# Reciprocal weight sums spread over rows by TensorE with a constant, and one exponential moved in ScalarE's order

### What is the reference?

```python
x = layernorm(x + attn(x))                       # elu(k) + 1, elu(q) + 1: the features
q = (rmsnorm(x) @ wq.T).reshape(B, L, NH, HD)    # NH = 16 heads, HD = 16
attn = softmax(where(mask, q @ k * scale, -inf)) # over 64 context tokens
out = (attn @ v).reshape(B, L, C) @ wo.T
x = layernorm(x + sigmoid(x @ wg.T) * out)
x = layernorm(x + experts(x))
```

### What was edited?

VectorE no longer writes `rsum_w`. TensorE transposes the reciprocal sums as they are (two transposes into 16 rows of `M`'s second half), VectorE copies these 16 x 256 values to `rsum_t`, and TensorE multiplies them by a constant of zeros and ones (`spread`, 256 columns more in `consts`), in two products of 16 rows that write the same place as before. The transposes stand two score products earlier in TensorE's order, the spreading products stand behind the weighted values, and VectorE's copy stands behind `features`. On ScalarE, in rounds that have both a batch a and a batch c, the features' exponential goes ahead of `exp_group(4)` and `exp_group(5)`. `last_batch` is as before.

```diff
@@ -74,7 +74,7 @@
 _at = 0
 for _n, _w in (("cos", T), ("sin", T), ("ident", P), ("head_of_row", HC), ("xhead_of_row", HC),
                ("half_of_row", 2), ("key", NT), ("place_of_row", NH), ("later", P),
-               ("base_slot", E), ("slot_mark", P)):
+               ("base_slot", E), ("slot_mark", P), ("spread", NC * P)):
     CONST[_n] = slice(_at, _at + _w)
     _at += _w
 CONST_W = _at
@@ -118,6 +118,7 @@
         xk_f = carve([NC, B, MEM], of="middle")
         sgate = carve([NT, D], of="middle")
         rsum_w = carve([NT, NH, HD], of="middle")
+        rsum_t = rsum_w[0:NH].rearrange("p t h d -> p (t h d)")[:, 0:T]
         rsum_f = carve([NC, T], of="middle")
         assert taken["middle"] == MID * GU_W
         mix_b = carve([NT, NH, HD], of="middle")
@@ -315,7 +316,7 @@
             s2_mm=GRP, s2_exp=GRP, av_mm=GRP // 2, att_ev=2, att_mm=1, r_lin=4, r_att=2, mix=2, mixed=1, mixed_mm=1, mixed_ev=1, o_mm=1,
             res1=1, stats=4, mv=4, var=4, rstd=2, shift=4, x1=2, x1_mm=1, x1_ev=1,
             xq_mm=1, xq_ev=1, gate_mm=1, gate_th=2, kblk=2, x_mm=2, xmax=2, xsub=2, xexp=2,
-            xpt_mm=2, xpt_ev=2, xav_mm=2, rsum=NT + 2, rsum_mm=1, rsum_ev=1, xatt=1, xo_mm=1, ygate=1, res2=1,
+            xpt_mm=2, xpt_ev=2, xav_mm=2, rsum=NT + 2, rsum_mm=2, rsum_ev=1, xatt=1, xo_mm=1, ygate=1, res2=1,
             x2=2, x2_mm=1, x2_ev=1, lg_mm=1, lbias=2, eprob=2, top=2, tsum=2,
             left=2, wraw=1, wrow=2, sel=1, sel_sum=1, pos_mm=1, pval=3, eight=2, idx_slot=1, keycol=2,
             row_out=16, slotted=16 * NT * TOPK,
@@ -822,10 +823,12 @@
                     context_turned(1)
                 if c is not None:
                     high_part()
+                if c is not None and a is not None:
+                    features_exp()
                 if a is not None:
                     exp_group(4)
                     exp_group(5)
-                if c is not None:
+                if c is not None and a is None:
                     features_exp()
                 if a is not None:
                     exp_group(6)
@@ -1124,9 +1127,11 @@
                     if t == NT - 1:
                         need(dve, "rsum", b, NT)
                         nc.vector.reciprocal(rsum[:], rsum[:]).then_inc(S["rsum"], 1)
-                        need(dve, "rsum", b, NT + 1)
-                        nc.vector.tensor_scalar(rsum_w[:], rsum[:].unsqueeze(3).broadcast_to([P, NT, NH, HD]), 1.0, None, ALU.mult
-                                                ).then_inc(S["rsum"], 1)
+
+                def weight_sums_kept():
+
+                    need(dve, "rsum_mm", b, 1)
+                    nc.vector.tensor_copy(rsum_t, M[0:NH, 1, 0:T]).then_inc(S["rsum"], 1)
 
                 def context_out():
 
@@ -1262,6 +1267,8 @@
                         low_part()
                 if a is not None and b is None:
                     centred()
+                if b is not None:
+                    weight_sums_kept()
                 if a is not None:
                     memory_out()
                 if b is not None:
@@ -1709,12 +1716,17 @@
 
                 def weight_sums_turned():
 
-                    need(pe, "rsum", b)
+                    need(pe, "rsum", b, NT + 1)
                     need(pe, "xpt_ev", b)
                     for t in range(NT):
-                        for n in range(NC):
-                            i = nc.tensor.transpose(M[:, 1, n * T + t * P:n * T + (t + 1) * P],
-                                                    rsum_w[:, t, n * HC:(n + 1) * HC].rearrange("p h d -> p (h d)"), ident)
+                        i = nc.tensor.transpose(M[0:NH, 1, t * P:(t + 1) * P], rsum[:, t], ident)
+                    i.then_inc(S["rsum_mm"], 1)
+
+                def weight_sums_spread():
+
+                    need(pe, "rsum", b)
+                    for n in range(NC):
+                        i = mm(M[:, 1, n * T:(n + 1) * T], con[0:NH, CONST["spread"]][:, n * P:(n + 1) * P], rsum_t)
                     i.then_inc(S["rsum_mm"], 1)
 
                 def context_out():
@@ -1832,12 +1844,15 @@
                     second(4)
                     second(5)
                     weighted(1)
+                if b is not None:
+                    weight_sums_turned()
+                if a is not None:
                     second(6)
                     second(7)
                 if b is not None:
-                    weight_sums_turned()
                     context_weighted(0)
                     context_weighted(1)
+                    weight_sums_spread()
                 if a is not None:
                     weighted(2)
                 if b is not None:
@@ -2136,6 +2151,7 @@
     con[:, CONST["key"]] = 2 * (np.arange(NT) * P + p) - EMPTY
     con[:, CONST["later"]] = np.arange(P)[None, :] > p
     con[:, CONST["slot_mark"]] = SLOTS - np.arange(P)
+    con[:, CONST["spread"]] = p == np.arange(NC * P) // HD
     con[:, CONST["base_slot"]] = SLOTS - CAP * np.arange(E)
     a["consts"] = con
     con[:, CONST["place_of_row"]] = p % NH == np.arange(NH)
```

### What does the profiler show before the change?

One profiled execution on the slowest core, in us unless ns is written; L12 is line 12 of the kernel. 1 busy time (PEld: TensorE's weight loads), 2 busy tenths in 40 slices (PEclk: granted clock), 3 DMA queues, 4 the chain that ended last, 5 costly groups with the idle time before them and its releaser, 6 DMA issues.

```text
span 330.2 us, 5903 instructions
## 1 busy us (share of the span) xinstructions
PE 288.5 (87%) x1984; PEld 185.8 (56%) x1984; DVE 226.7 (69%) x531; ACT 150.0 (45%) x274; POOL 152.0 (46%) x161
## 2 busy tenths in 40 slices
PE   8787888899889998889979887778999989999794
PEld 4564555667457766467745554435545445547573
DVE  0759765498966899868993667676877577660275
ACT  3620584227954258833288243310234334862034
POOL 2003023500252763763745537877785478885000
PEclk9999999999999999999999999999999999999999
DMA  7779906399996231445931659829589988657993
GB/s 231 269 211 335 296 23 174 108 284 324 384 310 178 93 121 60 133 135 163 346 141 57 187 170 324 238 69 289 123 208 298 301 215 148 78 65 99 329 391 136
DMA packets 46559, 66.42 MB, mean 201 GB/s; under 512 B 5920, under 2 KB 32413, under 8 KB 46531
## 3 DMA queue, kind: packets, MB, share of 16 engines
q1 hardware_dynamic: 38560, 56.46, 54.9%
q0 software_dynamic: 7248, 9.07, 13.6%
q10 hardware_dynamic: 722, 0.53, 0.6%
HBM read 37.04 MB, written 27.97 MB: 197 GB/s over the span
## 4 chain that ended last, share of the span: by engine, by line
PE 41%; DVE 21%; issue 11%; DMA 11%; ACT 9%; POOL 5%; POOLq 1%; SPq 0%; DVEq 0%; ACTq 0%
PE O L1494 13%; PE M L1494 12%; DMA acc_d<-xp_t,idx_out 8%; DVE nmax L1062 7%; PE SB L1494 7%; PE SA L1494 4%; POOL xin_d L588 3%; ACT probs L719 2%; PE O L2019 2%; DMA early<-acc_d 2%; DMA early<-weights 1%; ACT early L719 1%; DVE xp L1055 1%; DVE early L1073 1%; DVE xmax L1053 1%
## 5 line engine op out<-in xcount | busy, mean ns | idle before, releaser
L588 POOL DMA_INDIRECT xin_d<-row,idx_slot x48 | 47.5, 989 | 26.4 <-issue 12.6
L683 POOL DMA_INDIRECT acc_d<-xp_t,idx_out x29 | 44.9, 1547 | 17.1 <-ACT xp_t L933 6.6
L1494 PE MATMUL M<-middle 128*128 128x256 f32 (+3 forms) x144 | 27.1, 369 | 4.3 <-DVE middle L1135 1.3
L1494 PE MATMUL M<-ones_sq 128*128 128x512 bf16 x89 | 24.9, 404 | 1.4 <-POOL mhalf L540 1.4
L1494 PEld LDWEIGHTS M<-middle 128*128 128x128 f32 (+1 forms) x144 | 19.4, 189 | 11.6 <-issue 5.5
L642 POOL TENSOR_TENSOR early<-early 128x1024 f32<-128x1024 f32 x3 | 6.4, 2141 | 38.2 <-ACT early L729 38.1
L1494 PE MATMUL SA<-early 96*128 96x256 bf16 (+1 forms) x128 | 19.4, 274 | 3.2 <-DVE nmax L1062 1.7
L1494 PE MATMUL SB<-early 96*128 96x256 bf16 (+1 forms) x128 | 19.3, 273 | 2.5 <-DVE middle L1008 0.6
L1062 DVE TENSOR_REDUCE nmax<-SB 128x4 f32<-128x1024 f32 x16 | 19.5, 1220 | 2.5 <-PE SB L1494 2.5
L1062 DVE TENSOR_REDUCE nmax<-SA 128x4 f32<-128x1024 f32 x16 | 19.5, 1218 | 2.3 <-PE SA L1494 2.3
L1494 PE MATMUL O<-middle,early 128*128 128x256 f32 (+1 forms) x96 | 20.2, 355 | 0.7 <-DVE middle L1102 0.6
(11 more groups left out here) (304 smaller groups left out, 670.6 us busy)
## 6 DMA issues: line engine op xcount, KB each, us to landing
acc_d<-zeros SPq DMA_DIRECT2D x3, 2048.0 KB, 16.3
early<-early SPq DMA_DIRECT2D x46, 128.0 KB
xin_d<-zeros SPq DMA_DIRECT2D x1, 5136.0 KB, 19.5
early<-acc_d SPq DMA_DIRECT2D x20, 256.0 KB, 6.1
early<-wgu SPq DMA_DIRECT2D x12, 384.0 KB, 7.5
middle<-wgu SPq DMA_DIRECT2D x12, 384.0 KB, 6.3
probs<-xin_d SPq DMA_DIRECT2D x20, 160.5 KB, 3.9
gu_sb<-wgu SPq DMA_DIRECT2D x8, 384.0 KB, 6.3
```

The source lines that it names most:

```text
L588: nc.gpsimd.indirect_dma_start(xin_d, bass.IndirectOffsetOnAxis(ap=idx[:, t, k:k + 1], axis=0), rows[:, t, 0:ROW], None, bounds_check=SLOT ...
L683: nc.gpsimd.indirect_dma_start(acc_d[p % CHAINS], bass.IndirectOffsetOnAxis(ap=idx_out[:, p:p + 1], axis=0), yw[:, p % YRING, :], None, bo ...
L1494: return nc.tensor.matmul(o, l, r, start=start, stop=stop)
```

### What were the times without the change?

| | |
|---|---|
| time, median of 3 runs | 331.07 us (330.95 to 331.3) |
| the profiled execution: its own time, its span | 332.29 us, 330.2 us |
| TensorE busy | 288.5 us, 87% |
| VectorE busy | 226.7 us, 69% |
| ScalarE busy | 150.0 us, 45% |
| GpSimd busy | 152.0 us, 46% |
| granted TensorE clock | 1.0, in all 40 slices full |
| chain that ended last, by engine | PE 41%, DVE 21%, issue 11%, DMA 11%, ACT 9%, POOL 5% |

### What was expected?

It took the chain of waits through weighted values, VectorE's L1135 and the output projection as the bound, TensorE nearly gapless. Plus 1.0, 0.5 and 0.2 gave plus 1.7 us; taken slightly down, 332.6 us, range 330.7 to 334.1.

### Faster or slower?

New time over old: 1.0093, so slower.

The changed kernel took 334.71 us (median of five runs, 333.41 to 335.15), the kernel before 331.1 us on the same chip (five runs, 330.95 to 332.21). The ratio is 1.0093, with a 95% interval of 1.0063 to 1.0124: slower by 2 to 4 us. The profiled execution took 334.88 us, with a span of 332.8 us.

A forecast was written before the change was run, and what follows sets the result against it.

The forecast's parts named there:

- What releases the multiplication decides, and VectorE's removed work does not: Three rounds carrying a previous batch: the wait releasing VectorE's L1135 sets the time; VectorE's removed 0.51 us lay in idle time.
- The spreading products take 0.5 to 0.6 us: TensorE, behind the weighted products: two spreading products at 0.25 us each end about 0.5 to 0.6 us later.
- Third round plus 1.0, first plus 0.5, second plus 0.2: Later start of VectorE's L1135 in each round, or in the third of its projection; sum plus 1.7 us.
- The exponential ahead of two others delays the score product, and thereby the first round: First round: features' exponential (pitch 0.94) moves the product from 89.39 to near 90.3; L1135 at 93.15 against 92.67.
- The features will wait for GpSimd in the second round: Second round: features probably wait for GpSimd's end at 135.83, so at most half of removed L1128's excess (3.08 against 0.51) returns.
- Collisions may cost or return 0.65 us: ScalarE's later middle part pushes GpSimd's two later operations onto other VectorE steps; L1145 took 1.34 or 0.69 us.
- The larger constants land before anything waits for them: Constants load: the 128 KB more arrive before any wait for them, so no cost was counted.

### Why was the prediction right in its direction and wrong in its size?

The main cause of the measured outcome: the spread by TensorE stands on the chain of every one of the three rounds that carry a context attention. With the exponential's move taken back, and the spread alone left, the kernel took 335.07 us against 331.24 before; with the exponential's move alone it took 331.14. In a round the spreading products (1.13 us) and ScalarE's copy of their result (0.60 us) now run behind the weighted values and ahead of VectorE's multiplication, and the path up to it is 1.07, 1.13 and 1.29 us longer; it is not the full 1.7 because of what stood ahead of the multiplication before, the four transposes (0.60 us) and in the first two rounds VectorE's own work. With the spreading products put ahead of the weighted values, so that ScalarE's copy runs beside these, the third round's 1.29 us fell to 0.63: about half of the cost there is the place on the chain, and half is that the products take more of TensorE's time than the four transposes did (1.12 us against 0.60).

- *What releases the multiplication decides, and VectorE's removed work does not.* Right. Before, the multiplication waited in the third round for the weighted values only, while ScalarE copied beside them, and in the first two it followed VectorE's own previous operation, up to 1 us after the weighted values; after, it waits for ScalarE in every round.
- *The spreading products take 0.5 to 0.6 us.* This is the step that failed. The term came from the row of the output projection, 1.99 us for eight, as 0.25 us a product. But that projection is four calls in the code: a float32 product of 256 columns shows as two instructions in the profile, so a call costs 0.5 us, and the two spreading calls show as "x4" with 1.13 us. The forecast counted two products at 0.25 us where four instructions ran. That they have 16 rows instead of 128 made them no cheaper. The term was short by 0.5 to 0.6 us in each of three rounds, 1.6 to 1.9 us together; the forecast 332.6 us lay 2.1 us below the measured 334.71, and the three paths up to the multiplication grew by 3.49 us instead of 1.7.
- *Third round plus 1.0, first plus 0.5, second plus 0.2.* Measured 1.29, 1.07 and 1.13, so 0.3, 0.6 and 0.9 us more than forecast. In the third round the weighted products began 0.54 us behind the last score product, and not 0.97 as before, since the four old transposes no longer stand between them and the two new ones stand ahead; the forecast for this round had left that 0.43 us out, and it took back part of the mis-sized term. For the first round the forecast's own terms (90.3, then 0.55, 0.9, 0.6 and 0.65) add up to 93.0 and not to its 93.15, so plus 0.3 and not 0.5; the slip lay on the side of the measured value. In the second round the multiplication starts 0.46 us after ScalarE's copy ended, instead of 0.10 as in the others. The same was seen with the spread alone and in the changed kernel with two unused products put into a later gap of TensorE (0.46 and 0.45 us), and each time it started 0.2 us behind the end of a GpSimd DMA issue; why is open.
- *The exponential ahead of two others delays the score product, and thereby the first round.* The product does come later, by about 0.9 us, but the exponential moved alone made the first round 0.22 us shorter up to the multiplication, and the round without a context attention 0.39 us shorter. Together with the spread it neither cost nor gave anything in the first round (30.44 us with it, 30.47 without): in its old place it let the spreading products wait 0.91 us for VectorE's copy of the sums, which stands behind the features. In the round without a context attention VectorE's last operation on the linear memory used to run at 50.86 to 51.55 us into the start of a GpSimd operation, which took 2.52 us; now it is done before, GpSimd takes 2.13, and the small VectorE operation that waited for its end takes 0.27 us instead of 0.66. This gain of 0.4 us was missed.
- *The features will wait for GpSimd in the second round.* Right, and more fully than assumed: the removed repetition took 3.08 us beside a GpSimd operation, and the features grew from 1.21 to 3.01 us at the same place, ending 1.10 us after GpSimd's operation. The start of the multiplication was not brought forward by the removal.
- *Collisions may cost or return 0.65 us.* They did both: the stretch behind the multiplication is 0.30 us longer in the first round, where VectorE's addition of the residual takes 1.02 us instead of 0.69, and 0.35 us shorter in the second, where it is back to 0.69 from 1.34. Together that is next to nothing.
- *The larger constants land before anything waits for them.* Not settled. The first products that wait for the last weights start at 15.0 to 15.5 us in the executions with them and one at 14.6, against 15.05 and 14.8 without; that is within what executions differ by.
- The clock was not in the sum. It fell once in the changed kernel's profiled execution and cost 0.72 us there. But whole runs of the kernel before also have mean clocks between 0.987 and 1.0, as the changed kernel's have between 0.992 and 0.999, so the trace gives no part of the difference of the medians to it. The changed kernel's fastest run, with a mean clock of 0.999, still took 333.41 us, 2.3 us above the median before.

### What carries over to other kernels?

Work that moves from an engine with slack to TensorE has to be priced by calls of the same type, not by the instruction count of a profile row: count the calls in the code first, and divide. And before moving a small product or copy, ask what runs beside it: a copy that used to run beside a product cost nothing, and costs its full length once its input is made behind that product. Where two engines exclude each other at SBUF, taking one operation away lets the next one of that engine wait in its place, unless the other engine's operation moves too.

### What did the runs show of the hardware?

- At full clock a float32 product of 256 columns took 0.56 us with 16 rows (1.13 us for two calls) and 0.50 us with 128 (1.99 us for four), and showed as two instructions in the profile either way.
- VectorE's operation with two SBUF inputs, begun just behind GpSimd's, took 3.01 us instead of 1.21 and ended 1.10 us after GpSimd's ended; the one-input repetition with a broadcast, 3.08 us instead of 0.51. The changed kernel's features of the first round, begun while GpSimd's operation ran, took 2.31 us and ended 1.08 us after it. With the exponential moved alone they began 0.21 us after that operation had ended, and took 1.21 us.
- TensorE's granted clock fell to 0.50 (1.2 of 2.4 GHz) for 3 to 4 us in stretches in which it was busy all the time: once in the changed kernel, twice where the spread stood ahead of the values, and not in the same stretches of the other executions. In the changed kernel with two unused products put ahead of the third round's output projection it fell once, later, with TensorE 0.82 to 1.00 busy. It cost 0.72 us on the chain in the one place where it can be read alone. What TensorE did ahead of the fall was much the same without one (1.60 of 3.0 us busy ahead of it in the changed kernel, 1.64 of 3.0 in the same place before), so the cause stays open. The Trainium skill, "TensorE: Matmul & The Clock Gate", section "What's actually happening", says that activity releases the clock and idling takes it back, and that the moment differs from run to run; the two levels agree with these rows, and so does the end of the execution with the exponential moved alone, where no matmul ran any more and the clock stood at 0.50; whether idle time set off the falls in the rounds, no run here shows.
